# The causal mask of the maximum pass, added by TensorE instead of VectorE

### Which function is being tuned?

```python
scores = jnp.einsum('bhtd,bhsd->bhts', q, k) / jnp.sqrt(jnp.float32(D))
causal = jnp.triu(jnp.ones((T, T), dtype=bool), k=1)
scores = jnp.where(causal[None, None], -jnp.inf, scores)
att = jax.nn.softmax(scores, axis=-1)
y = jnp.einsum('bhts,bhsd->bhtd', att, v)
```

### What does the change do?

The three products of a diagonal unit on TensorE (scores, then two that add the mask, all on the unit's own 64 rows) replace the addition that VectorE made while it took the maximum. One of the two added products is 128 columns wide, the other 64. Each has a weight load of its own. VectorE's masked instruction, which wrote the masked scores to a bf16 tile and gave its maximum in a second instruction, becomes the same plain reduction that the other units use. The score pairs of the second pass are issued with the half first that the last unit did not use. `vector_share` of a diagonal unit is 0.08 smaller, which moves units between slots.

```diff
-    return (0.60 if kc < t // 4 else 0.15 + P * (t % 4 + 1) / 960) + 0.19 * (s in CHUNK_END)
+    return (0.60 if kc < t // 4 else 0.07 + P * (t % 4 + 1) / 960) + 0.19 * (s in CHUNK_END)
...
         def attn_pe(pe, lo, hi):
+            half = [1]
+
             def scores_t(g, s, a_):
...
-                for b in range(2):
+                order = (1 - half[0], half[0])
+                for b in order:
                     m = pe.matmul(st[a_][:, b, off:512], kT[gpar][rows[b], j, a_, :],
                                   qT[gpar][rows[b], 4 * c + off // P:4 * c + 4, a_, :], start=True, stop=j < 4 * c)
                 if j >= 4 * c:
-                    for b in range(2):
+                    for b in order:
...
-                    for b in range(2):
+                    for b in order:
...
-                pe.matmul(o[:, 0:n], qT[gpar][rows, t, h // 2, :], kT[gpar][rows, 4 * kc:4 * kc + n // P, h // 2, :],
-                          start=True, stop=True).then_inc(sq_done, 1)
+                half[0] = h % 2
+                m = pe.matmul(o[:, 0:n], qT[gpar][rows, t, h // 2, :],
+                              kT[gpar][rows, 4 * kc:4 * kc + n // P, h // 2, :], start=True, stop=kc < c)
+                if kc == c:
+                    pe.matmul(o[:, n - 128:n], eye64[rows, 64:192], mask_q64[rows, 0:128], start=False, stop=False)
+                    m = pe.matmul(o[:, n - 64:n], eye64[rows, 0:128], mask_q64[rows, 0:64], start=False, stop=True)
+                m.then_inc(sq_done, 1)
...
-                m = mpart[:, (t // 4) % 2, t % 4, h, kc:kc + 1]
-                if kc == t // 4:
-                    dve.tensor_tensor_reduce(masked[u % 3][:, 0:n], sq[u % 3][:, 0:n], mask_row[:, 512 - n:512],
-                                             1.0, -3.0e38, ALU.add, ALU.max, accum_out=m).then_inc(max_done, 1)
-                else:
-                    dve.tensor_reduce(m, sq[u % 3][:, 0:n], AX.X, ALU.max).then_inc(max_done, 1)
+                dve.tensor_reduce(mpart[:, (t // 4) % 2, t % 4, h, kc:kc + 1], sq[u % 3][:, 0:n], AX.X, ALU.max)\
+                   .then_inc(max_done, 1)
...
-            steps(dve.memset(mask_row[:, 0:384], 0.0))
-            steps(dve.tensor_copy(mask_row[:, 384:512], con["mask_qk"]))
...
-    put("mask_qk", np.where(r[None, :] > r[:, None], MASKED, 0.0))
+    put("mask_q64", np.where(r[None, :] > half, MASKED, 0.0))
```

More of the change, by code:

```diff
@@ L144 @@
 PACK_TILES = (16, 20, 24)
-CONSTS = dict(ident=128, mask64=128, mask_qk=128, before=128, ones=128, eye64=192, cos=NT * D, sin=NT * D,
+CONSTS = dict(ident=128, mask64=128, mask_q64=128, before=128, ones=128, eye64=192, cos=NT * D, sin=NT * D,
               upto=E0 * E0, iota=E0, tiles=NS)
@@ L205, in build @@
         bcon = sb("bcon", [P, 5 * 128 + 192], BF16)
-        identb, mask64, mask_qk, beforeb, onesb = (bcon[:, 128 * i:128 * i + 128] for i in range(5))
+        identb, mask64, mask_q64, beforeb, onesb = (bcon[:, 128 * i:128 * i + 128] for i in range(5))
         eye64 = bcon[:, 5 * 128:5 * 128 + 192]
@@ L276, in build @@
                   for i in range(2 * 6)]
-        mask_row = sb("mask_row", [P, 512], BF16)
-        masked = [consts[:, 128 + 256 * i:384 + 256 * i].bitcast(BF16) for i in range(2)]
-        masked.append(sb("masked", [P, 512], BF16)[:, :])
         mpart = sb("mpart", [P, 2, 4, HG, NCH])
```

### Where does the old version spend its time?

How to read it: one execution, slowest core, us unless ns; L and a number is a source line. 1 busy time by engine, 2 the same in 40 slices (tenths; PEclk the granted TensorE clock), 3 DMA queues, 4 the chain that set the end, 5 groups by cost and what they waited for, 6 DMA issues and landing times.

```text
span 1882.9 us, 34018 instructions
## 1 busy us (share of the span) xinstructions
PE 1577.3 (84%) x12373; PEld 706.9 (38%) x12373; DVE 1345.5 (71%) x3608; ACT 1058.8 (56%) x1445; POOL 384.3 (20%) x485
## 2 busy tenths in 40 slices
PE   4762976967969999997389898999999999999798
PEld 3662952944922222232222232323232223232455
DVE  4544446347379998990689999999999999993422
ACT  3331320411438787888226777777777777778442
POOL 3125033035032131010022434121213131010000
PEclk8885975965979999999678999999999999999799
DMA  7211241211241414110231322222222223110100
GB/s 291 60 51 31 63 99 40 62 44 40 65 90 20 68 24 72 20 24 18 43 58 18 46 46 43 49 40 52 41 50 38 53 36 54 27 21 15 44 1 23
DMA packets 244036, 93.04 MB, mean 49 GB/s; under 512 B 207024, under 2 KB 239792, under 8 KB 242464
## 3 DMA queue, kind: packets, MB, share of 16 engines
q1 hardware_dynamic: 239264, 80.43, 20.9%
q0 software_dynamic: 4608, 10.43, 1.9%
HBM read 25.09 MB, written 15.40 MB: 22 GB/s over the span
## 4 chain that ended last, share of the span: by engine, by line
PE 46%; DVE 31%; issue 10%; POOL 5%; DMA 4%; ACT 3%; DVEq 0%; POOLq 0%; ACTq 0%
DVE mpart L1109 21%; PE oacc L700 11%; PE sq L685 8%; PE st L906 6%; PE sq L916 6%; PE st L812 4%; POOL xs_dram L576 3%; PE st L662 3%; DVE consts L1106 3%; ACT xT L980 2%; PE sq L822 2%; DVE masked L1106 1%; POOL xn L584 1%; PE oacc L855 1%; DMA big<-big 1%
## 5 line engine op out<-in xcount | busy, mean ns | idle before, releaser
L1109 DVE TENSOR_REDUCE mpart<-sq 128x1 f32<-128x512 f32 x1152 | 708.0, 681 | 44.3 <-PE sq L685 43.1
L685 PE MATMUL sq<-big 64*128 64x512 bf16 (+3 forms) x1920 | 553.2, 373 | 99.9 <-DVE mpart L1109 35.2
L980 ACT ACTIVATE big<-st 128x1024 f32<-128x1024 f32 x480 | 431.2, 898 | 286.8 <-PE st L669 156.9
L700 PE MATMUL oacc<-big 128*9 128x512 f32 (+3 forms) x1920 | 435.4, 532 | 4.3 <-issue 2.6
L700 PE MATMUL oacc<-xT,big 128*9 128x512 f32 (+3 forms) x1920 | 435.4, 532 | 0.0
L980 ACT ACTIVATE xT<-st 128x1024 f32<-128x1024 f32 x480 | 429.5, 895 | 6.7 <-PE st L669 3.1
L662 PE MATMUL st<-big 64*128 64x512 bf16 (+3 forms) x1920 | 408.3, 350 | 28.1 <-ACT xT L980 16.9
L685 PEld LDWEIGHTS sq<-big 64*128 64x128 bf16 x1920 | 140.0, 94 | 691.8 <-DVE mpart L1109 409.8
L1106 DVE CUSTOM_DVE_ANT_0 consts<-sq,mask_row 128x384 bf16<-128x384 f32 (+3 forms) x512 | 234.6, 486 | 48.3 <-PE sq L685 46.2
L1039 ACT ACTIVATE y<-st 128x512 f32<-128x512 f32 x124 | 74.1, 597 | 198.6 <-PE st L906 198.6
L662 PEld LDWEIGHTS st<-big 64*128 64x128 bf16 x1920 | 106.1, 94 | 101.5 <-ACT xT L980 49.6
(11 more groups left out here) (197 smaller groups left out, 1399.2 us busy)
## 6 DMA issues: line engine op xcount, KB each, us to landing
big<-in_w SPq DMA_DIRECT2D x8, 1024.0 KB, 13.9
y<-xs_dram SPq DMA_DIRECT2D x28, 256.0 KB, 3.2
ys_dram<-big SPq DMA_DIRECT2D x28, 256.0 KB, 2.4
big<-big SPq DMA_TRANSPOSE x192, 3.2
xs_dram<-big POOLq DMA_DIRECT2D x1, 1984.0 KB, 13.5
big<-in_moe_w SPq DMA_DIRECT2D x1, 1728.0 KB, 7.2
x<-in_x SPq DMA_DIRECT2D x1, 1024.0 KB, 5.3
xs_dram<-xn,slot POOLq DMA_INDIRECT x64
```

The costliest lines, as they stand in the source:

```text
L685: pe.matmul(o[:, 0:n], qT[gpar][rows, t, h // 2, :], kT[gpar][rows, 4 * kc:4 * kc + n // P, h // 2, :], start=True, stop=True).then_inc(sq ...
L700: m = pe.matmul(oacc[32 * h:32 * h + D + 1, off:512], vpad[gpar][:, j, h, :], probs[s % 2][h // 2][:, h % 2, off:512], start=(j == 0), sto ...
L980: act.activation(probs[s % 2][a_][:, :, off:512], st[a_][:, :, off:512], ACT.Exp)\
L1109: dve.tensor_reduce(m, sq[u % 3][:, 0:n], AX.X, ALU.max).then_inc(max_done, 1)
```

### What were the times without the change?

| | value |
|---|---|
| time, median of 3 runs | 1888.52 us (1887.06 to 1889.72) |
| the profiled execution's own time | 1884.71 us |
| its span in the profile | 1882.9 us |
| TensorE matmuls (PE) busy | 1577.3 us, 84% |
| TensorE weight loads (PEld) busy | 706.9 us, 38% |
| VectorE (DVE) busy | 1345.5 us, 71% |
| ScalarE (ACT) busy | 1058.8 us, 56% |
| GpSimd (POOL) busy | 384.3 us, 20% |

### What happened to the run time?

The edit cost 0.64% of the run time.

| | before | after |
|---|---|---|
| time, median | 1889.08 us (1887.06 to 1889.72, 4 runs) | 1900.37 us (1899.4 to 1900.9, 4 runs) |
| ratio, 95% interval | | 1.0064 (1.0051 to 1.0077) |
| span of the profiled execution | 1882.9 us | 1899.1 us |
| TensorE matmuls busy | 1577.3 us | 1612.8 us |
| VectorE busy | 1345.5 us | 1337.0 us |

The change makes the kernel 0.64% slower, 11.3 us by the medians, where 46 us faster was forecast. VectorE's busy time, which was to fall by 115 us, fell by 8.5 us.

A forecast was written before the change was run, and what follows sets the result against it. The prediction took VectorE, 94% busy in the attention stretches, as the tighter limit. Of 115 us less VectorE work, 40%, 46 us, was to reach the end, with TensorE's added 61 us partly hidden: 1842 us, range 1806 to 1873 us.

The forecast's parts named there:

- A unit saves about 150 ns: VectorE, each diagonal unit: masked instruction plus readout 765 ns against 615 ns for a plain reduction; 115 us over 768 units.
- VectorE is the tighter one: Attention stretches: VectorE and TensorE both look 94% busy, but VectorE's time is real while the matmuls' durations overlap.
- 40% of the saving reaches the end: Whole kernel: of the 115 us less work for VectorE, 46 us was expected to shorten the time.
- TensorE's 80 ns a unit: Added products on diagonal units: 192 more columns, 61 us in all, on one half of the rows, vanishing where VectorE limits.
- carry a lead over: Slots holding diagonal and full units in a row: three banks and the new shares let a lead pass between units.
- The strongest way to the other side: Around the diagonal TensorE is the true limit: all 61 us enter, 25 us come back, 1925 us; slower had chance 0.09.

### Why was the prediction wrong?

Main cause: the mask cost next to nothing on VectorE, and it costs the kernel some 20 us on TensorE. With the two added products alone, VectorE's masked instruction kept, the kernel went from 1888.5 to 1908.3 us; with VectorE's masked instruction then replaced by the plain reduction it took 1906.4 us. That price is the products', VectorE gives back a few microseconds at most, and the new slot list returns a few more (alone it gained 3.6 us), which leaves about the 1900.4 us of the whole change.

- **"A unit saves about 150 ns": this step failed, and the forecast with it.** The prediction set the masked instruction's whole length and its readout, 682 + 83 = 765 ns, against the plain reduction's share of busy time, 615 ns. That is the length of one instruction on one side and the pace of many on the other. The plain reduction's own length is 681 ns, and masked ones overlap just as plain ones do: in the trace they start 0.61 us apart at 512 columns and 0.47 to 0.48 us at 384, and the readout of 83 ns runs under the tail of its instruction and the head of the next. VectorE's busy time fell by 8.5 us in the whole kernel, where 115 us were forecast. The Trainium skill, VectorE: DVE Perf Modes, section "Two Vector instructions with no wait between them", says that an operation that writes out its accumulator is two instructions. The trace agrees with that (768 readouts beside 768 masked instructions); that there are two did not make them dearer here.
- **"VectorE is the tighter one", and 40% of the saving reaches the end:** the share had next to no saving to work on. Nor was VectorE alone the limit. In the chain that ended last, VectorE's lines of the maximum pass held 25% of the span before, and TensorE's lines for both passes' scores and for the weighing (L685, L662, L700 of the kernel before) 22%; after the change it is 17% against 30%.
- **TensorE's 80 ns a unit, 61 us in all, which vanish where VectorE is the limit: this step failed too.** The size of 80 ns is what the traces show where an engine waits for the unit (0.37 us from the start of the score product to VectorE's start before, 0.46 us with the products). Most of it was hidden: 19.8 us over 768 units are 26 ns each, a third. But it does not vanish where VectorE is over 90% busy. Cut at the same exponentials, a stretch without diagonal units took 25.33 us without the products and 25.32 us with them and the plain reduction; one with diagonal units went from 7.49 to 8.06 us while VectorE's work stayed at 6.86 and 6.85 us. There the products count twice: those of the last unit stand in front of the weighing of the values and put it off (0.21 us from that unit's score product to the weighing before, 0.29 us with them), and after the weighing, when VectorE has drained its banks, those of the first unit lengthen VectorE's wait. These delays were read at a few weighings of one stretch; their sum over the whole kernel wasn't taken.
- **Slots and shares "carry a lead over":** in the traces three banks do not carry one across the weighing of the values. The idle time ahead of VectorE's reductions rose from 113.5 to 137.1 us.
- **The strongest way to the other side** named 1925 us by all 61 us of TensorE's work less 25 us from VectorE. The direction was the one that came, with both terms oversized: the products cost about 20 us, and VectorE's relief was next to none. It had a chance of 0.09 with every other way to be slower.
- **The order of the halves** wasn't given a term. Alone it does nothing (1887.1 against 1888.5 us). The smaller `vector_share`, which only moves units between slots, gained 3.6 us alone (ratio 0.9982, 0.9973 to 0.9992); why stays open.

### What carries over to other kernels?

Before work is moved off an engine, price it by the distance between the starts of its instructions in a row, and price the work that replaces it in the same way; a mean length on one side and busy time divided by the count on the other makes a saving out of nothing. A step put between a producer and the engine that waits for it costs at each handover where no buffer is ahead, even if the waiting engine looks like the limit, and once more where it stands in front of the producer's next job. When a change carries a retuned constant along, try the constant alone: here it was the only part that gained.

### What did the runs show of the hardware?

VectorE's masked add-and-maximum over 512 columns, out of PSUM with a bf16 copy written to SBUF, keeps the pace of a bare maximum: 0.61 us from start to start, readout included.

Matmuls that use different halves of TensorE's rows can start out of the program's order. In the kernel with products and plain reduction, the program issues a unit's score product, its two mask products, and then the next score pair. The trace has, by start:

```profile
1260.75 0.39 PE L684 MATMUL sq<-big 64*128 64x512 bf16 x1
1260.77 0.39 PE L660 MATMUL st<-big 64*128 64x512 bf16 x1
...
1260.98 0.22 PE L687 MATMUL sq<-bcon 64*128 64x128 bf16 x1
1261.03 0.19 PE L688 MATMUL sq<-bcon 64*128 64x64 bf16 x1
1261.06 0.38 PE L660 MATMUL st<-big 64*128 64x512 bf16 x1
```

One product of the pair (the first L660 line) starts 20 ns after the unit's scores and ahead of the unit's own mask products (L687, L688), which come before it in the program. The unit uses one half of the rows and the pair both, so it is taken to be the product on the free half; the lines shown do not name the half. The Trainium skill, TensorE: Matmul & The Clock Gate, section "Part 3: Packing small matmuls — row/col tiling", has matmuls start strictly in program order; this trace differs, and the measurement decides. It may also be why the order of the halves made no difference (1887.1 against 1888.5 us); no run tests that reason.
